# Softmax division moved from the probabilities to the attention outputs in a fused two-layer kernel

**Profiler page.** One profiled execution on the slowest core, in us unless ns is written; L12 is line 12 of the kernel. 1 busy time (PEld: TensorE's weight loads), 2 busy tenths in 40 slices (PEclk: granted clock), 3 DMA queues, 4 the chain that ended last, 5 costly groups with the idle time before them and its releaser, 6 DMA issues.

```text
span 1656.7 us, 32336 instructions
## 1 busy us (share of the span) xinstructions
PE 1544.6 (93%) x8710; PEld 1248.1 (75%) x8711; DVE 1137.0 (69%) x2485; ACT 754.0 (46%) x2298; POOL 425.0 (26%) x471
## 2 busy tenths in 40 slices
PE   4999999978999999979999989999999999999998
PEld 3566666646777777768888878888788887878886
DVE  2667767776488888867777767777777767443354
ACT  2135656642456555544444444444444444323331
POOL 3012222226266666622221221222122211010000
PEclk9899999998999999989999999999999999999999
DMA  6324675337443456437877876787778786434421
GB/s 203 146 71 157 215 257 200 101 121 240 140 128 96 127 155 198 142 111 230 274 252 251 280 227 237 232 282 231 272 241 280 232 288 198 148 109 135 136 73 51
DMA packets 208829, 309.27 MB, mean 187 GB/s; under 512 B 19827, under 2 KB 159635, under 8 KB 204004
## 3 DMA queue, kind: packets, MB, share of 16 engines
q1 hardware_dynamic: 173284, 193.00, 36.7%
q0 software_dynamic: 24528, 84.78, 15.7%
q10 hardware_dynamic: 10928, 30.54, 4.7%
HBM read 249.79 MB, written 58.46 MB: 186 GB/s over the span
## 4 chain that ended last, share of the span: by engine, by line
PE 84%; issue 5%; DVE 4%; ACT 3%; DMA 2%; SPq 1%; POOL 1%; ACTq 0%; DVEq 0%; POOLq 0%
PE ps L1086 15%; PE ps L1068 7%; PE ps L1077 7%; PE ps L1069 7%; PE ps L915 5%; PE ps L1013 4%; PE ps L1015 4%; PE ps L1014 4%; PE ps L1122 4%; PE ps L1123 4%; PE ps L1124 4%; PE ps L1088 3%; PE ps L939 2%; PE ps L941 2%; PE ps L940 2%
## 5 line engine op out<-in xcount | busy, mean ns | idle before, releaser
L779 ACT ACTIVATE p_all<-p_all,negmax 128x544 f32<-128x544 f32 x256 | 191.7, 749 | 347.6 <-DVE negmax L1526 347.5
L1086 PEld LDWEIGHTS ps<-stage,cache 128*128 128x128 f32 x2048 | 251.2, 193 | 74.5 <-DVE stage L1543 27.6
L1086 PE MATMUL ps<-stage,cache 128*128 128x128 f32 x2048 | 278.7, 279 | 26.1 <-issue 15.9
L1526 DVE CUSTOM_DVE_ANT_0 p_all<-ps,mask_all 128x544 f32<-128x544 f32 x256 | 185.2, 723 | 29.2 <-DVE mask_all L1517 8.9
L1068 PE MATMUL ps<-cache,q_all 128*128 128x288 f32 x512 | 169.2, 412 | 0.7 <-ACT stage L745 0.7
L1013 PE MATMUL ps<-w_hi,x_hi 128*128 128x512 f32 x384 | 158.6, 413 | 6.1 <-DVE x_lo L1453 5.1
L1077 PE MATMUL ps<-ident,p_all 128*128 128x128 f32 x1024 | 154.7, 274 | 2.5 <-DVE p_all L1534 2.5
L1379 DVE TENSOR_TENSOR w_lo<-cache,w_hi 128x1024 fp32r<-128x1024 f32 x94 | 114.6, 1220 | 59.5 <-ACT w_hi L640 57.7
L1069 PE MATMUL ps<-cache,q_all 128*128 128x256 f32 x512 | 153.8, 382 | 0.0
L1543 DVE COPY stage<-ps 128x256 f32<-128x256 f32 x256 | 108.3, 423 | 66.1 <-PE ps L1078 58.1
L1015 PE MATMUL ps<-w_hi,x_lo 128*128 128x512 f32 x384 | 151.1, 393 | 0.0
(11 more groups left out here) (232 smaller groups left out, 3137.6 us busy)
## 6 DMA issues: line engine op xcount, KB each, us to landing
cache<-in_k_pages SPq DMA_DIRECT2D x512, 128.0 KB
cache<-in_experts SPq DMA_DIRECT2D x16, 1536.0 KB, 7.2
rope_dram<-stage SPq DMA_DIRECT2D x80, 256.0 KB, 2.5
q_all<-rope_dram SPq DMA_DIRECT2D x32, 512.0 KB
arena<-o_dram SPq DMA_DIRECT2D x30, 448.0 KB, 3.9
routed_dram<-arena ACTq DMA_DIRECT2D x47, 256.0 KB, 2.0
wstage<-in_wqkv SPq DMA_DIRECT2D x11, 1024.0 KB, 5.4
o_dram<-acc ACTq DMA_DIRECT2D x4, 2048.0 KB, 10.5
```

Source lines behind the costliest of these rows:

```text
L779: nc.scalar.activation(p_sb[n % RING][:, :], p_sb[n % RING][:, :], ACT.Exp, bias=negmax[:, n % RING:n % RING + 1], scale=-1.0, accum_out=r ...
L1086: mm(bank(6)[:, 0:P], v_sb[slot][:, c, hk * D:(hk + 1) * D], pt_sb[n % 2][:, c * P:(c + 1) * P], start=c == 0, stop=False)
L1526: nc.vector.tensor_tensor_reduce(out=p_sb[n % RING][:, :], in0=ps[n % 2][:, FIRST:FIRST + LK], in1=mask[slot][:, :], scale=1.0, scalar=3.0 ...
```

**Starting point.**

| What | Time |
|---|---|
| median of three runs | 1662.9 us |
| profiled execution, own time | 1658.78 us |
| its span | 1656.7 us |
| TensorE matmul busy | 1544.6 us (93%) |
| VectorE busy | 1137.0 us (69%) |
| ScalarE busy | 754.0 us (46%) |
| VectorE, scaling the probabilities (L1534) | 256 times 505 ns, 129.2 us |
| ScalarE, exponential (L779) | 256 times 749 ns, 191.7 us |
| VectorE, masked extreme (L1526) | 256 times 723 ns, 185.2 us |
| TensorE's share of the chain that ended last | 84% |

**Reference program.**

```python
    scores = jnp.einsum('bqhd,bkhd->bhqk', q, k_all) * SCALE
    scores = jnp.where(valid[:, None, None, :], scores, -1e+30)
    probs = jax.nn.softmax(scores, axis=-1)
    o = jnp.einsum('bhqk,bkhd->bqhd', probs, v_all)
    o = o.reshape(bsz, seqlen, HQ * D)
    return jnp.einsum('bse,de->bsd', o, Wo)
```

**Modification.** The probabilities go into the product with the values as the exponential left them. The row sums of a group's 32 steps are kept in 32 columns, in one of two sets by the group's parity. Once a group, TensorE turns the set into 32 rows of 128, VectorE inverts them, and ScalarE's queue stores them to `inverse_dram` by head and token, in four pieces. In the output projection a third load for each head brings the inverses of seven groups to all 128 partitions, and VectorE multiplies the raw outputs by them before ScalarE rounds them; for the last group the inverses of all heads are loaded in four pieces after the last step. TensorE's loop over the groups now has two groups in its body.

```diff
             for h in range(2, 4):
                 load_head(h, h % 2)
+            sp.wait_ge(inverse_stored, (G + 1) * (BG * DMA))
+            for quarter in range(4):
+                heads_of = slice(quarter * HQ // 4, (quarter + 1) * HQ // 4)
+                sp.dma_start(last_scale[:, heads_of, :],
+                             inverse_dram[heads_of, G - 1, :].unsqueeze(0).to_broadcast([P, HQ // 4, P])).then_inc(last_in, DMA)
...
+        def load_scale(queue, h, s):
+
+            of = (inverse_dram[h:h + 1, 0:G - 1, :] if isinstance(h, int) else inverse_dram[bass.ds(h, 1), 0:G - 1, :])
+            queue.dma_start(scale_raw[s], of.rearrange("o g t -> o (g t)").to_broadcast([P, (G - 1) * P])).then_inc(head_in[s], DMA)
...
                 sp.dma_start(wo_raw[s], wo_of).then_inc(head_in[s], DMA)
+                load_scale(sp, h, s)
...
+            def store_inverse(g):
+
+                act.wait_ge(inverse_ready, g + 1)
+                for n in range(BG):
+                    to = (inverse_dram[:, g, n * S:(n + 1) * S] if isinstance(g, int) else
+                          inverse_dram[:, bass.ds(g, 1), n * S:(n + 1) * S].rearrange("h o t -> h (o t)"))
+                    act.dma_start(to.rearrange("(k r) t -> k r t", r=REP),
+                                  inverse_t[n * HK:(n + 1) * HK, :].rearrange("k (r t) -> k r t", r=REP)).then_inc(inverse_stored, DMA)
...
-            def head_split(h, s, landed, free=None):
-                act.wait_ge(head_in[s], landed)
+            def head_split(h, s, free=None):
+                act.wait_ge(head_scaled, h + 1)
...
             def p_transpose(i, n):
-                pe.wait_ge(p_ready, i + 1)
+                pe.wait_ge(exp_done, i + 1)
...
+            def sums_transpose(parity):
+
+                transpose(bank(7)[0:STEPS, 0:P], rowsum[:, parity * STEPS:(parity + 1) * STEPS], ident[:, :]).then_inc(sums_turned, 1)
...
-            def normalise(i, n):
-                dve.wait_ge(exp_done, i + 1)
-                nc.vector.reciprocal(rowsum[:, n % RING:n % RING + 1], rowsum[:, n % RING:n % RING + 1]).then_inc(sum_inverse, 1)
-                dve.wait_ge(sum_inverse, i + 1)
-                nc.vector.tensor_scalar(p_sb[n % RING][:, :], p_sb[n % RING][:, :], rowsum[:, n % RING:n % RING + 1], None,
-                                        ALU.mult).then_inc(p_ready, 1)
+            def inverse(g):
+
+                dve.wait_ge(sums_turned, g + 1)
+                dve.wait_ge(inverse_stored, g * (BG * DMA) + BG * DMA)
+                nc.vector.reciprocal(inverse_t[:, :], bank(7)[0:STEPS, 0:P]).then_inc(inverse_ready, 1)
...
+            def scale_head(h, s, landed):
+
+                dve.wait_ge(head_in[s], landed)
+                nc.vector.tensor_tensor(o_raw[s], o_raw[s], scale_raw[s], ALU.mult).then_inc(head_scaled, 1)
+
+            def scale_last(h):
+                of, by = ((ot_sb[:, h, :], last_scale[:, h, :]) if isinstance(h, int) else
+                          tuple(a[:, bass.ds(h, 1), :].rearrange("p o t -> p (o t)") for a in (ot_sb, last_scale)))
+                nc.vector.tensor_tensor(of, of, by, ALU.mult).then_inc(last_scaled, 1)
...
-            for h in range(2):
-                last_low(h, h)
-            with dve.Fori(1, HQ // 2) as h:
+            dve.wait_ge(last_in, 4 * DMA)
+            scale_last(0)
+            scale_last(1)
+            last_low(0, 0)
+            last_low(1, 1)
+            scale_head(2, 0, 6 * DMA)
+            with dve.Fori(1, HQ // 2 - 1) as h:
                 for s in range(2):
+                    scale_head(h * 2 + (s + 1), 1 - s, h * (3 * DMA) + (3 + 3 * s) * DMA)
+                    scale_last(h * 2 + s)
                     head_low(h * 2 + s, s)
                     last_low(h * 2 + s, s)
+            scale_head(HQ - 1, 1, HQ // 2 * (3 * DMA))
+            for h in range(HQ - 2, HQ):
+                scale_last(h)
+                head_low(h, h % 2)
+                last_low(h, h % 2)
```

**After the run.** Change in run time: +8.5%.

The changed kernel takes 1805.07 us (median of four runs, 1799.21 to 1808.48) against 1662.38 us: a ratio of 1.0853, 95% interval 1.0833 to 1.0873, slower by 143 us.

What follows compares the result with a forecast made beforehand. TensorE was taken to set the pace in the attention steps, and a serial ring of load, scaling and low parts in the output projection. Terms: -15 + 91 + 9 = +85 us, giving 1748 us, range 1725 to 1780.

Steps and rivals of the forecast that it cites:

- The term of the attention steps: Attention steps: less VectorE work shortens weight loads' waits for its mask copy, 22.3 us in all; 15 us gain taken.
- one small store a group cost next to nothing: Attention steps: one transpose and one small store a group were taken to cost next to nothing.
- The term of the handover: Handover to output projection: last group's inverses, 2 MB via DRAM, about 13 us, TensorE covering about 4: +9 us.
- The ring's term: Output projection: load, scaling and low parts in series, 28 turns of 8.75 us instead of 5.5: +91 us.
- the case in which the loads keep pace: Output projection keeps 5.5 us a head, only attention gain and handover count: about 1657 us; faster 0.03, within 0.3% 0.02.

**Why the prediction was right in its direction and wrong in its size.**

**The main cause was foreseen, and is shown.** The prediction said that the output projection would fall from TensorE's 5.5 us a head to a ring of 8.75 us, since VectorE scales head h+1 before it makes the low parts of head h, while the loads of head h+1 wait for the low parts of head h-1: +91 us. In the trace of the changed kernel 27 of the 28 turns take 8.84 us on average. With VectorE's two steps exchanged, so that the low parts of a head come before the scaling of the next, and every load kept, the kernel took 1703.94 us instead of 1805.07, and the heads' stretch shrank by 91.8 us. With the order kept and the third load left out it still took 1762.1 us, 7.60 us a turn. So the serial order is the main cause of the slowdown, and the added load lengthens each turn by about 1.2 us.

**The term of the attention steps failed: "one small store a group cost next to nothing".** The prediction took 15 us of gain, from weight loads that waited 22.3 us for VectorE, and nothing for the stores. A gain of that size is there: with the four stores of a group issued one a step, the attention stretch was 687.7 us against 702.9 before, 15.2 less. That it fits so well is partly luck, since the 15 was picked and not added up, and only 9.4 of the 15.2 us are idle time of TensorE; the rest is shorter matmul time. As changed, the four issues stand in a row in ScalarE's own queue, 682 to 1350 ns each, 3.9 us in all at the first group. ScalarE's next copy is late, and TensorE waits 2.0 to 3.2 us at each of seven groups; after five of these waits the products run at half clock for some us. That cost 23.4 us, and made +8.2 us out of -15. The prediction counted one small store a group, as data in the background, and not four instructions in the queue of an engine that had 1.3 us free in a step.

**The term of the handover failed: +9 us at 312 GB/s.** The rate was taken from loads of other data, and the step that failed is that it would hold here. The load of the last group's inverses, whose source is 32 rows of 512 bytes, 4 KB apart, ran at 65 to 78 GB/s and kept TensorE waiting 32.1 us. With the same values laid in one row of 16 KB, each of its four pieces landed 4.3 to 6.9 us after its issue, TensorE waited 9.7 us, and the kernel took 1773.14 us. The size that the prediction gave is about what this load costs when its source is contiguous.

**The sum.** Forecast 1748 us, range 1725 to 1780; measured 1805.07. The two missed terms are 23 us each (+8.2 for -15, and 32 for 9), 46 of the 57 us. The ring's term was nearly right: its 28 turns took 256.1 us where the same heads took 157.7 before, +98.4 for +91. Its first turn alone took 17.5 us, in part because one scaling on VectorE took 6.94 us instead of 1.09 beside an addition on GpSimd. The few us that are left are less than the scatter of the runs (1799 to 1808).

With the exchanged order, the stores issued one a step and the last group's inverses in one row, all three together, the kernel takes 1661.04 us, a ratio of 0.9993 to the one before. The gain in the attention steps, 15.2 us, is paid back in the heads, whose stretch is still 15.2 us longer: TensorE waits 9.8 us at the handover and 6.2 us for the first low parts behind it, where the kernel before has one wait of 3.6 us, and its products take 2.8 us more. That also was near the time forecast for the case in which the loads keep pace, 1657 us.

**What to carry to other kernels.**

When work is moved into a loop with two buffers, write down what each load waits for and what each engine does in order between that wait and the next: if an engine waits for load h+1 before it finishes what frees the buffer for load h+2, the loop runs at the length of the whole chain. Here exchanging two steps took 101 us off. A small store still costs the queue of the engine that issues it; count its issue in the slack of that engine's step, here 0.7 us against 1.3. A rate measured on one load need not hold for another: here 312 GB/s on rows that are read once became 65 to 78 on short rows that are read 128 times over.

**What the runs showed that was not expected.**

Broadcasting 32 rows of 512 bytes that lie 4 KB apart to 128 partitions moved 65 to 84 GB/s, whether the busy share of the DMA engines was 0.49 to 0.52 (the load cut by heads) or 0.73 to 0.75 (cut by partitions). The same values from one contiguous 16 KB landed in 4.3 to 6.9 us per 512 KB, with four such loads in flight. Loads of 512-byte runs from distinct rows shared a queue that moved 312 GB/s while busy, and broadcasts of one 3584-byte row landed in 4.5 us. So neither 512-byte runs nor repeated reading were slow alone here; whether it is the two together or the step of 4 KB was not tried.

TensorE's last product before the wait at the handover started at 1446.3 us. Its granted clock was 0.50, that is 1.2 GHz, from 1451 us to the end of the wait at 1478.8, and 0.88 on average through the heads that follow (1500 to 1730 us) against 1.00 in the heads before (1500 to 1605 us). In those heads that cost nothing visible, since TensorE waited for VectorE in each turn anyway. In the attention steps it did cost: after five of the seven waits for the stores, a pair of products of 0.59 us took 1.03 to 1.06.

In all eight kernels GpSimd runs one addition on 128x4096 elements early in the heads, about 8.9 us long, and one VectorE instruction that meets it takes 5.8 to 9.8 us instead of 0.7 to 1.1. Each time it ends 0.5 to 1.0 us after GpSimd does. In the kernel before that is a subtraction of 5.79 us, and TensorE waits 3.6 us behind it; with the three edits together it is one of 8.98 us, and TensorE waits 6.2. That GpSimd's addition is the cause is inferred from these times; no run moves it.
